# Graph layers by one-hot look-up: five key blocks for four, look-up banks released by the pick, VectorE steps per quad

## The diff under test

Five blocks of 640 keys replace four of 512: an edge has 20 candidates (320 columns) for 25 (400), and its look-up takes ten matmuls for eight. The number of the tile is now the node's tile divided by five (a multiplication and a shift, `FIFTH`), so that `keys` has two more steps that depend on each other. The six PSUM banks are divided anew: four for the candidates of a quad, two for the matrices of a quad. The candidates' banks come free with the pick's multiplication (`picked_set`); the matrices' banks with the second multiplication, per quad. The pick's multiplication stays per duo; the first reduction, the second multiplication and the second reduction are one operation per quad. TensorE looks up both duos and then makes the matrices of the quad. `picked` and `by_in` lie in the memory of `t0_buf`. The stacking of node parts for the first table keeps its four groups (`STACKS`).

```diff
-    BLOCKS = 4
+    BLOCKS = 5
     BLOCK_TILES = -(-TILES // BLOCKS)
     BLOCK_W = BLOCK_TILES * D
     PADDED = BLOCKS * BLOCK_TILES
+    STACKS = 4
+    FIFTH, FIFTH_BITS = 205, 10
...
-        ps_table = [ps(f"ps_table_{h}", [P, BANKS, 512]) for h in range(2)]
+        ps_banks = ps("ps_table", [P, 2 * BANKS, 512])
+        ps_table = [ps_banks[:, h * BANKS:(h + 1) * BANKS, :] for h in range(2)]
+        by_type = ps_banks[:, QUAD:2 * BANKS, :].rearrange("p b e -> p (b e)").rearrange(
+            "p (t o i) -> p t o i", t=QUAD, i=D)
...
-            def products(lay, m, parity, q, duo):
-                quad = m * lay.quads + q
-                pe.wait_ge(match_set[lay.n], quad + 1)
+            def look_up(lay, m, parity, q, duo):
+                pe.wait_ge(match_set[lay.n], lay.quads_done(m, q))
...
-                wait_past(pe, products_used[lay.n], lay.done(*before, duo))
+                wait_past(pe, picked_set[lay.n], lay.picks_done(*before, duo))
                 b = lay.half(parity, q)
                 for t, edges in columns:
                     for g in range(BLOCKS):
                         for half in range(2):
-                            last = pe.matmul(ps_table[duo][:, t, 0:BLOCK_W], hot_key[:, b, g, edges],
+                            last = pe.matmul(ps_banks[:, duo * DUO + t, 0:BLOCK_W], hot_key[:, b, g, edges],
                                              node_halves[:, half, g, :, :].rearrange("p f j -> p (f j)"),
                                              start=(g == 0 and half == 0), stop=(g == BLOCKS - 1 and half == 1))
                     last.then_inc(looked_up[lay.n], 1)
-                for t, edges in columns:
+
+            def products(lay, m, parity, q):
+                wait_past(pe, products_used[lay.n], lay.quads_done(m, q - 1))
+                b = lay.half(parity, q)
+                for c in range(QUAD):
                     for k, mats_part in enumerate(lay.mats):
-                        last = pe.matmul(ps_table[duo][:, DUO, t * D * D:(t + 1) * D * D],
-                                         hot_type[0:lay.strips, b, edges],
+                        last = pe.matmul(by_type[:, c, :, :].rearrange("p o i -> p (o i)"),
+                                         hot_type[0:lay.strips, b, c * P:(c + 1) * P],
                                          mats_part, start=(k == 0), stop=(k == len(lay.mats) - 1))
                 last.then_inc(products_ps[lay.n], 1)
...
                     for duo in range(QUAD // DUO):
-                        products(lay, m, parity, q, duo)
+                        look_up(lay, m, parity, q, duo)
+                    products(lay, m, parity, q)
...
             def keys(lay, m, parity, base):
...
+                dve.tensor_scalar(match_i[:, 1, own], match_i[:, 0, own], float(FIFTH), None, ALU.mult
+                                  ).then_inc(match_step[lay.n], 1)
+                dve.wait_ge(match_step[lay.n], base + 2)
+                dve.tensor_scalar(match_i[:, 1, own], match_i[:, 1, own], FIFTH_BITS, None,
+                                  ALU.logical_shift_right).then_inc(match_step[lay.n], 1)
+                dve.wait_ge(match_step[lay.n], base + 3)
+                dve.scalar_tensor_tensor(out=match_cols[:, parity, 0, own], in0=match_i[:, 1, own],
+                                         scalar=-float(BLOCKS * P), in1=src_sb[:, edges], op0=ALU.mult, op1=ALU.add)
...
             def make_rows(lay, m, half, q, base, between):
...
-                    dve.wait_ge(products_ps[lay.n], lay.done(m, q, duo))
-                    sources = source[:, own:own + DUO, :]
-                    dve.tensor_tensor(picked[:, :, :, :],
-                                      ps_table[duo][:, 0:DUO, 0:BLOCK_W].rearrange("p t (f j) -> p t f j", f=D),
+                    dve.wait_ge(looked_up[lay.n], m * lay.share + (own + DUO))
+                    dve.tensor_tensor(picked[:, duo * DUO:(duo + 1) * DUO, :, :],
+                                      ps_banks[:, duo * DUO:(duo + 1) * DUO, 0:BLOCK_W].rearrange(
+                                          "p t (f j) -> p t f j", f=D),
                                       hot_tile[:, half, own:own + DUO, :].unsqueeze(2).to_broadcast(
-                                          [P, DUO, D, BLOCK_TILES]), ALU.mult).then_inc(match_step[lay.n], 1)
-                    done(1)
-                    dve.tensor_reduce(sources, picked[:, :, :, :], AX, ALU.add).then_inc(match_step[lay.n], 1)
-                    done(2)
-                    wait_past(dve, rows_made[lay.n], m * lay.duos + own // DUO)
-                    dve.tensor_tensor(by_in[:, :, :, :],
-                                      ps_table[duo][:, DUO, 0:DUO * D * D].rearrange("p (t o i) -> p t o i", t=DUO, i=D),
-                                      sources.unsqueeze(2).to_broadcast([P, DUO, D, D]), ALU.mult
-                                      ).then_inc(products_used[lay.n], 1)
-                    dve.wait_ge(products_used[lay.n], lay.done(m, q, duo))
-                    dve.tensor_reduce(lay.rows[:, half, lay.own + own:lay.own + own + DUO, 0:D],
-                                      by_in[:, :, :, :], AX, ALU.add).then_inc(rows_made[lay.n], 1)
+                                          [P, DUO, D, BLOCK_TILES]), ALU.mult).then_inc(picked_set[lay.n], 1)
+                own = q * QUAD
+                sources = source[:, own:own + QUAD, :]
+                dve.wait_ge(picked_set[lay.n], lay.picks_done(m, q, 1))
+                dve.tensor_reduce(sources, picked[:, :, :, :], AX, ALU.add).then_inc(match_step[lay.n], 1)
+                dve.wait_ge(match_step[lay.n], base + 1)
+                wait_past(dve, rows_made[lay.n], lay.quads_done(m, q - 1))
+                dve.wait_ge(products_ps[lay.n], lay.quads_done(m, q))
+                dve.tensor_tensor(by_in[:, :, :, :], by_type, sources.unsqueeze(2).to_broadcast([P, QUAD, D, D]),
+                                  ALU.mult).then_inc(products_used[lay.n], 1)
+                dve.wait_ge(products_used[lay.n], lay.quads_done(m, q))
+                dve.tensor_reduce(lay.rows[:, half, lay.own + own:lay.own + own + QUAD, 0:D],
+                                  by_in[:, :, :, :], AX, ALU.add).then_inc(rows_made[lay.n], 1)
```

More of the change, by code:

```diff
@@ L40, in half, with picks_done, quads_done @@
         return (parity * self.quads + q) % 2
-    def done(self, m, q, duo):
+    def picks_done(self, m, q, duo):
         return m * self.duos + (q * QUAD // DUO + duo + 1)
+    def quads_done(self, m, q):
+        return m * self.quads + (q + 1)
 def build(nc, x, src, dst, edge_attr, type_8, type_90, Ws, Wa, weight, w_comp,
@@ L81, in build @@
     PADDED = BLOCKS * BLOCK_TILES
-    assert PADDED == TILES + 2 and BLOCKS == 4
+    STACKS = 4
+    STACK_TILES = PADDED // STACKS
+    FIFTH, FIFTH_BITS = 205, 10
+    assert PADDED == TILES + 2 and PADDED % STACKS == 0
+    assert all(t * FIFTH >> FIFTH_BITS == t // BLOCKS for t in range(PADDED))
     assert BLOCK_W <= 512 and DUO < BANKS and DUO * D * D <= 512
@@ L159, in build @@
         src_w = sb("src_w", [P, D])
-        work_sizes = [2 * SHARE * BLOCK_TILES, DUO * D * BLOCK_TILES, SHARE * D, SHARE * D, DUO * D * D]
+        work_sizes = [2 * SHARE * BLOCK_TILES, SHARE * D, SHARE * D]
         work_at = [sum(work_sizes[:k]) for k in range(len(work_sizes) + 1)]
-        work = sb("work", [P, work_at[-1]])
-        hot_tile, picked, source, src_dot, by_in = [work[:, work_at[k]:work_at[k + 1]] for k in range(5)]
+        parts_size = 3 * PADDED * D // 2
+        work = sb("work", [P, max(work_at[-1], parts_size)])
+        hot_tile, source, src_dot = [work[:, work_at[k]:work_at[k + 1]] for k in range(3)]
         hot_tile = hot_tile.rearrange("p (h c j) -> p h c j", h=2, c=SHARE)
-        picked = picked.rearrange("p (t f j) -> p t f j", t=DUO, f=D)
         source = source.rearrange("p (c f) -> p c f", f=D)
         src_dot = src_dot.rearrange("p (c f) -> p c f", f=D)
-        by_in = by_in.rearrange("p (t o i) -> p t o i", t=DUO, o=D)
-        node_parts = work[:, 0:3 * PADDED * D // 2].bitcast(BF16).rearrange(
-            "p (k g f j) -> p k g f j", k=3, g=BLOCKS, f=D)
+        node_parts = work[:, 0:parts_size].bitcast(BF16).rearrange(
+            "p (k g f j) -> p k g f j", k=3, g=STACKS, f=D)
         dst_w = sb("dst_w", [P, D])
@@ L177, in build @@
         t0_buf = sb("t0_buf", [P, 2, RW])
+        t0_flat = t0_buf[:, :, :].rearrange("p h c -> p (h c)")
+        pick_size, in_size = QUAD * D * BLOCK_TILES, QUAD * D * D
+        assert pick_size + in_size <= 2 * RW
+        picked = t0_flat[:, 0:pick_size].rearrange("p (t f j) -> p t f j", t=QUAD, f=D)
+        by_in = t0_flat[:, pick_size:pick_size + in_size].rearrange("p (t o i) -> p t o i", t=QUAD, o=D)
         rel_parts = t0_buf[0:D, :, :].rearrange("p h c -> p (h c)").bitcast(BF16)[:, 0:3 * RW].rearrange(
@@ L237, in build @@
         out_buf = sb("out_buf", [P, 2, GROUP, D])
```

(45 more changed lines are left out.)

## The program it belongs to

```python
def layer0(h, he, Ws, Wa, weight, w_comp, src, dst, rel_type):       # 90 relation types
    W_rel = jnp.matmul(w_comp, V).reshape(num_rels, in_dim, out_dim)
    h_src = h[src]
    e = jnp.concatenate([h_src @ Ws.T, he @ Ws.T, h[dst] @ Ws.T], axis=1) @ Wa.T
    msg = jnp.einsum('ei,eio->eo', h_src, W_rel[rel_type]) * e
    return jax.ops.segment_sum(msg, dst, num_segments=n_nodes)

def layer1(features, edge_src, edge_dst, edge_type, edge_emb, ...):   # 8 edge types
    A = edge_emb[edge_type].reshape(-1, MSG_DIM, HID_DIM)
    m = jax.ops.segment_sum(jnp.einsum('emh,eh->em', A, features[edge_src]), edge_dst, n_nodes)
    ...                                                               # a GRU cell on m and features
x = _layernorm(x + layer0(...)); x = _layernorm(x + layer1(...))
```

## The kernel as it stood

| | before |
|---|---|
| median of 3 runs | 6886.2 us |
| profiled execution, its span | 6902.76 us, 6901.0 us |
| mean granted TensorE clock | 0.895 of 2.4 GHz |
| TensorE busy | 5373.3 us (78%) |
| VectorE busy | 5410.9 us (78%) |
| ScalarE busy | 3741.1 us (54%) |
| of it Abs (L867) and Relu (L871) of the keys | 1511.0 and 1251.8 us |
| GpSimd busy | 4044.5 us (59%) |
| chain that ended last: VectorE, TensorE, issue | 41%, 27%, 15% |

### Its profile

One profiled execution on the slowest core, in us unless ns is written; L12 is line 12 of the kernel. 1 busy time (PEld: TensorE's weight loads), 2 busy tenths in 40 slices (PEclk: granted clock), 3 DMA queues, 4 the chain that ended last, 5 costly groups with the idle time before them and its releaser, 6 DMA issues.

```text
span 6901.0 us, 98662 instructions
## 1 busy us (share of the span) xinstructions
PE 5373.3 (78%) x31149; PEld 4751.1 (69%) x31149; DVE 5410.9 (78%) x9661; ACT 3741.1 (54%) x4749; POOL 4044.5 (59%) x4261
## 2 busy tenths in 40 slices
PE   4678888888888888888737887877788777777863
PEld 1467777777777777777627777767777777767763
DVE  6698888888888889888827777777777777777763
ACT  5645555555555555555415555555555555555543
POOL 3455565555665556555555666666666666655655
PEclk8789999999999999999958999999999989988985
DMA  9511111111111111111121111111111111111110
GB/s 317 205 24 32 32 29 32 26 32 32 32 32 29 32 26 32 32 32 30 28 54 16 15 14 14 14 14 14 14 14 14 14 14 11 14 14 14 14 17 9
DMA packets 628149, 239.39 MB, mean 35 GB/s; under 512 B 520873, under 2 KB 601468, under 8 KB 627449
## 3 DMA queue, kind: packets, MB, share of 16 engines
q10 hardware_dynamic: 421742, 84.19, 6.8%
q0 software_dynamic: 136160, 39.20, 5.8%
q1 hardware_dynamic: 70186, 115.26, 4.7%
HBM read 72.97 MB, written 164.99 MB: 34 GB/s over the span
## 4 chain that ended last, share of the span: by engine, by line
DVE 41%; PE 27%; issue 15%; another core or an unknown queue 12%; ACT 3%; DMA 1%; DVEq 1%; ACTq 0%; POOL 0%; SPq 0%; POOLq 0%
PE ps_table L700 21%; DVE work L1209 11%; DVE work L1214 9%; DVE work L1217 8%; DVE scanned L1176 6%; PE ps_table L706 3%; DVE rows L1222 1%; ACT hot_key L867 1%; PE ps_misc L681 1%; DVE he_dot L1273 1%; DVE he_dot L1259 1%; DMA relation_table<-scanned 1%; PE ps_table L813 0%; DVE work L1228 0%
## 5 line engine op out<-in xcount | busy, mean ns | idle before, releaser
L700 PE MATMUL ps_table<-node_halves,hot_key 128*128 128x400 f32 x19968 | 4321.8, 371 | 1079.6 <-DVE work L1217 585.3
L700 PEld LDWEIGHTS ps_table<-node_halves,hot_key 128*128 128x128 f32 x19968 | 3867.0, 203 | 1292.6 <-DVE work L1217 650.7
L867 ACT ACTIVATE hot_key<-ps_misc,less_key 128x512 fp32r<-128x512 f16 x2496 | 1511.0, 688 | 2755.2 <-remote 1453.5
L531 POOL DMA_INDIRECT rows<-relation_table,idx x1976 | 1880.3, 952 | 1314.6 <-PE ps_table L700 591.0
L531 POOL DMA_INDIRECT rows<-type_table,idx x1976 | 1872.6, 948 | 1216.2 <-PE ps_table L700 510.5
L1209 DVE TENSOR_TENSOR work<-ps_table,work 128x800 f32<-128x800 f32 x1248 | 1224.1, 981 | 976.4 <-remote 526.9
L1214 DVE TENSOR_REDUCE work<-work 128x32 f32<-128x800 f32 x1248 | 1231.0, 986 | 42.8
L871 ACT ACTIVATE hot_key<-hot_key,ones 128x2048 fp32r<-128x2048 f32 x624 | 1251.8, 2006 | 20.4
L1217 DVE TENSOR_TENSOR work<-ps_table,work 128x512 f32<-128x512 f32 x1248 | 863.0, 692 | 43.4
L1222 DVE TENSOR_REDUCE rows<-work 128x32 f32<-128x512 f32 x1248 | 857.6, 687 | 42.5
L706 PE MATMUL ps_table<-rel_mats,hot_type 90*128 90x256 bf16 x3744 | 533.6, 279 | 7.1 <-issue 7.0
(11 more groups left out here) (205 smaller groups left out, 1601.2 us busy)
## 6 DMA issues: line engine op xcount, KB each, us to landing
scanned<-scanned ACTq DMA_DIRECT2D x52, 992.0 KB
relation_table<-scanned SPq DMA_DIRECT2D x50, 765.0 KB
relation_table<-t_buf SPq DMA_DIRECT2D x48, 765.0 KB
rows<-relation_table,idx POOLq DMA_INDIRECT x1976
rows<-type_table,idx POOLq DMA_INDIRECT x1976
scanned<-scanned ACTq DMA_DIRECT2D x52, 496.0 KB
he<-in_edge_attr SPq DMA_DIRECT2D x48, 496.0 KB
type_table<-t_buf SPq DMA_DIRECT2D x14, 448.0 KB
```

The lines of the kernel that those rows point to most:

```text
L531: pool.indirect_dma_start(out=rows[:, k, :], out_offset=None, in_=table, in_offset=bass.IndirectOffsetOnAxis(ap=index[:, k:k + 1], axis=0) ...
L700: last = pe.matmul(ps_table[duo][:, t, 0:BLOCK_W], hot_key[:, b, g, edges], node_halves[:, half, g, :, :].rearrange("p f j -> p (f j)"), s ...
L867: act.activation(hot_key[:, b, g, :], match_bank[:, 0, :], ACT.Abs, bias=less_key[:, g:g + 1])
```

## A guess before measuring

TensorE and GpSimd were taken to bound the look-up stages at about 8.0 us per quad, 8.75 expected with bursts of scans. Saving 1.15 us x 624 quads = 720 us gave 6165 us, range 5940 to 6480.

## Timing with the edit

New time over old: 1.0136, so slower.

The changed kernel takes 6979.01 us (median of 10 runs, 6962.81 to 6998.35) against 6884.84 us of the kernel before (median of 10, 6850.78 to 6901.36): ratio 1.0136, 95% interval 1.0118 to 1.0155. It is slower by 1.4%, where 6165 us was forecast.

A forecast was written before the change was run, and what follows sets the result against it.

The forecast's parts named there:

- the engines wait for each other: Look-up stages: TensorE and VectorE, each busy 81%, wait since a duo's banks return only after 0.98 + 0.99 + 0.69 us.
- TensorE's busy 8.0 us per quad as its floor: Look-up stages: TensorE keeps about 8.0 us per quad after the change; stages expected at 8.75 with bursts of scans.
- VectorE's saving: VectorE in the look-up stages: new operations 5.54 against 6.69 us, with gaps and key steps 1.2 us less per quad.
- The fixed part per operation: VectorE operations: cost taken as about 0.155 us plus 1.02 ns per element.
- TensorE's look-ups paced by columns: TensorE's look-ups: ten matmuls of 320 columns cost what eight of 400 do, so about 8.0 us per quad stays.
- The strongest way to the other side: TensorE's look-ups: f32 weight load paces at 0.178 us, 1.42 us more per quad, about 6950 us; slower given 0.10.
- ScalarE below both, its round trip nearly as long: ScalarE's key groups: grow about 690 to about 4430 us, below TensorE and GpSimd; round trip nearly as long as TensorE's quad.
- The forecast gain: Both look-up stages: 1.15 us saved on each of 624 quads, 720 us in all, giving 6165 us.
- GpSimd's floor: GpSimd's gathers: 38 per chunk of six quads at 0.95 + 0.30 us, 47.5 us, or 7.9 us per quad.

## Review

### Why the prediction was wrong

**The main cause.** The change makes VectorE's path shorter and ScalarE's longer, and with the gathers running it is ScalarE's that counts; without them the same change gains 8.5%. GpSimd's gathers make TensorE's reports of finished matmuls (its semaphore signals) late: between the end of a quad's transposes and the signal that ScalarE waits for lie 2.0 us on average in the kernel before and 3.3 us in the changed one, and 0.01 us with the gathers taken out of either. That lateness lies in a ring of TensorE and ScalarE, since the one-hot matrices have two buffers; ScalarE's fifth block adds 1.0 us per quad to the ring (busy 3741.1 to 4357.8 us). With four blocks and all else of the change the kernel takes 0.9889 of the time before, with five 1.0136. The fifth block's ScalarE work alone accounts for 1.9% of those 2.5%: taken away while TensorE still did ten matmuls, the ratio is 0.9940. A third buffer with the keys spread one quad earlier, which opens the ring, gives the same back (0.9935). The ring of the changed kernel stands in its chain in order of time (start us, length us, what): ScalarE's work, the wait for a late report, ScalarE's work again, and then the look-ups that waited for it:

```profile
2005.38 0.66 ACT hot_type L893
2006.04 4.22 another core or an unknown queue
...
2010.28 3.00 ACT hot_key L888 x5
...
2016.21 0.71 ACT hot_type L893
...
2017.04 5.71 PE ps_table L717 x20
```

**What bounds the kernel where the change acts.** The prediction said that the engines wait for each other because a duo's banks come free late, took TensorE's busy 8.0 us per quad as its floor and counted everything above it as wait for VectorE. This step failed. In the kernel before, a good part of the idle time was already of another kind, and the page said so: 526.9 us of VectorE's idle time before the pick and most of ScalarE's before its first step had "remote" as releaser, a name for a wait whose end the profile couldn't explain. In the semaphore events nearly all of these waits of ScalarE end on TensorE's signal after the transposes, posted over 1.5 us after their end; about 965 of the 1453.5 us in the kernel before, and about 1500 of the 1916.9 us in the changed one, lie behind that end. The waits of the kernel before (engine, line, releaser: us in total, times, longest):

```profile
ACT hot_key L867 <- remote: 1453.5, 229, 37.1
POOL rows L531 <- PE ps_table L700: 1101.5, 627, 29.4
...
PE ps_table L700 <- DVE work L1217: 585.3, 368, 31.5
```

The waits of the changed kernel:

```profile
ACT hot_key L888 <- remote: 1916.9, 359, 30.6
...
PEld ps_table L717 <- issue: 1006.6, 925, 9.2
...
PE ps_table L717 <- ACT hot_type L893: 515.7, 253, 2.5
...
PE ps_table L717 <- DVE t_buf L1231: 58.8, 51, 25.6
```

TensorE's wait for VectorE fell from 585.3 us to 58.8, as the early release should make it, and a wait of 515.7 us for ScalarE and longer stops in issue (1006.6 us before the look-ups' loads, 622.3 us in the kernel before) took its place. Even with all of the change but the fifth block the gain was 1.1%; and with TensorE looking up four of the five blocks, a fifth less of its look-up work, the changed kernel became only 0.9% faster, so TensorE's busy time was no floor either. VectorE's relief went off the critical path.

**VectorE's saving** was sized right: forecast 0.82, 1.48 and 1.21 us per operation, measured 817, 1486, 1225 and 1221 ns. Busy it is 1.06 us less per quad (660.8 us over 624), the rest of the forecast 1.2 being gaps. (The fixed part per operation that the prediction names, 0.155 us, doesn't follow from its rows, which give about 0.167; its terms were worked out with the latter.)

**TensorE's look-ups paced by columns** was right but for 0.18 us per quad: loads of 320-column matmuls come 0.147 us apart, of 400-column ones 0.178, so 40 of the first take 5.88 us and 32 of the second 5.70. The strongest way to the other side, pace by the f32 weight load, was wrong in its cause; that its 6950 us lie close to the measured 6979 is luck. A load of the look-ups' f32 weights does last longer in the rows (188 ns in the median for 98 ns of bf16), but it overlaps. The Trainium skill, "TensorE: Matmul & The Clock Gate", section "Weight-path perf modes", says that the fast weight load is not used for FP32 weights; the durations agree with that.

**ScalarE below both, its round trip nearly as long** was seen and then given no price. (Its own growth was put at 690 us and measured at 617.) Its share of busy time (54%) said nothing; what counted was that its work, TensorE's and the late reports stand in series. With reports on time the ring would have been harmless: without gathers the five-block kernel has ScalarE busy 81% and 2% of the chain.

**The forecast gain** exists where the gathers are away: 5913.08 us for the kernel before and 5410.74 us for the changed one, 8.5% less by the ratios (0.7894 to 0.8632), against the 10.5% that the prediction gave for the real kernel. There the kernel before is held by VectorE (75% of the chain), just as the prediction thought of it with gathers. **GpSimd's floor** of 7.9 us per quad was computed as a pace only, and with 47.5 us of gathers in a chunk of about 60 us it was not reached. Taking the gathers away removes that pace and the late reports together, and shortens the changed kernel by 22% and the kernel before by 14%. No run took the one away without the other, but the waits tell them apart: VectorE, the one engine that waits for gathered rows, waited for them 7.7 us in all in the changed kernel and 2.5 us in the kernel before, while VectorE's pick and ScalarE's first step wait for TensorE's signals. How much of the 22% and 14% comes by way of TensorE's granted clock, which stood at 0.947 and 0.945 without the gathers (0.880 and 0.895 with them), isn't separated.

Open: which part of a gather does it (the issuing on GpSimd, its small packets, its semaphore increments), which wasn't tried, and why the lateness grew from 2.0 to 3.3 us with the change; with four blocks and all else of the change it is already 3.0 us, so most of the growth is not the fifth block's. Open too is why the fifth block's work on ScalarE costs about 135 us, where half of its 1.0 us per quad would be 310. The lateness is read from profiled executions; that it is there in the others too is only argued, from their equal times (6981.55 us profiled, 6979.01 us median).

### What to carry to other kernels

Where a page shows waits that end on "remote" or an unknown queue, compare the end of the instruction that should release them with the start of the one released (here 2004.6 and 2010.28 us), before counting that idle time for the partner that you mean to relieve. Work taken from one engine and given to another is worth what the ring through the second one has free: list for each double-buffered tile the whole round (who fills, who uses, how long the reports take), not the busy shares. When less work on the apparent bottleneck moves nothing (a fifth of the look-ups away: 0.9%), take out the engine that nobody suspects.

### What the runs showed of the hardware

- TensorE's completion signals after the transposes were late by 2.0 us on average in the kernel before and 3.3 us in the changed one, up to 10 us, while GpSimd issued indirect DMAs beside it (38 per 60 us, 0.95 us each), often in bunches with about 0.1 us from one signal to the next. With those DMAs replaced by one plain load per chunk the same signals came after 0.01 us. VectorE's own signals were not late: that of a reduction which ended at 2028.21 us was posted at 2028.22, in the midst of a stretch where a signal of TensorE came 3.9 us after the end of its matmul. The Trainium skill, "Perfetto Trace Analysis", section "Summary: the profiler window per engine type", says that a TensorE row's end is estimated and leaves out the propagation of the semaphore: the rows here show nothing of the lateness; the semaphore events do, and "remote" as releaser points to them.
- In the same stretches TensorE's issue stopped for steps of about 0.7 us with no wait before it. Steps between look-up matmuls of over 0.36 us with no wait add up to about 445 us in the changed kernel, 160 us in the kernel before, and 0.8 us in the changed kernel without the gathers.
- With a fifth of the look-up matmuls left out TensorE's mean granted clock fell from 0.880 to 0.822 (levels 2.4 and 1.2 GHz), while it idled more between quads; without gathers and nearly without idling it was 0.947.
